# A second-half front computed inside the last batch of the first half, with extra matmuls in TensorE's waits

### What is the reference?

```
x = x + layernorm(attn_block(layernorm(x)))       # first half
x = x + layernorm(ffn_block(layernorm(x)))        # second half

def attn_block(x):      # x (8, 512, 128), 16 heads of 8
    xn = rmsnorm(x) * norm1_w;  q, k, v = xn @ wq, xn @ wk, xn @ wv
    idx_scores = sum_h wI * relu(qI @ kI.T)                  # 4 index heads of 64
    mask = causal & top_k(idx_scores, 64)
    x = x + softmax(where(mask, q @ k.T / sqrt(8), NEG)) @ v @ wo
    xn2 = rmsnorm(x) * norm2_w
    wdense = top-2 of softmax(xn2 @ gate_w), renormalised    # 4 experts
    return x + sum_e wdense[e] * (gelu(xn2 @ w1[e] + b1[e]) @ w2[e] + b2[e])   # width 512

def ffn_block(h):       # 8 experts of width 336
    probs = softmax(h @ router_w.T)
    a_h = gelu(h @ actor_w1.T + actor_b1)                    # width 50
    k = argmax(clip(a_h @ actor_w2.T + actor_b2, -30, 30)) + 1      # 1 to 6
    scores = where(rank(probs) < k, probs, 0)
    return sum_e scores[e] * ((silu(h @ gate_w[e].T) * (h @ up_w[e].T)) @ down_w[e].T)
```

### Which lines change?

Three things are done. First, the front of the second half for batch 0 moves from between the halves into the last batch of the first half: normalisation, transpose, split, router and ranks into its attention, actor and expert weights into its expert stretch. Second, the splits of the gate and up weights move into that expert stretch, in thirds, on ScalarE and VectorE; the down weights are split behind the last expert product, on ScalarE and VectorE in place of GpSimd. Third, `keep_busy` issues products of constants whose results are overwritten: 4 behind the transpose of `xm` in every batch with a next one (6 in the last), 8 ahead of the first expert sum, 2, 3 and 3 ahead of the next three, and 14 ahead of the transpose of `xm` in the last batch.

```diff
@@ sync
             sp.wait_ge(split_done.sem, split_done.at(NB - 1, NSPLIT))
+            sp.wait_ge(bad_ready.sem, bad_ready.at(NB - 1, NT))
             for n, (src, cols, _, _) in enumerate(SPLIT2):
                 sp.dma_start(stage2[:, n, 0:cols], src).then_inc(weights2_in[n].sem, 16)
@@ shared
+        N3 = N2 // 3
+        thirds = [(s, c) for c in range(3) for s in range(2)]
+        part2 = lambda s, c: (stage2[:, s, N3 * P * c:N3 * P * (c + 1)], SPLIT2[s][2][:, N3 * P * c:N3 * P * (c + 1)],
+                              SPLIT2[s][3][:, N3 * P * c:N3 * P * (c + 1)])
@@ gpsimd, body
+                if not ahead:
+                    power(rsx, vex, NT, var2_ready, 1, rstd2_ready)
+                    nc.gpsimd.memset(wT2[:, :, :], 0.0).then_inc(wT2_zero.sem, 1)
@@ gpsimd, between the halves
-            power(rs, ve, NT, var2_ready, 1, rstd2_ready)
-            nc.gpsimd.memset(wT2[:, :, :], 0.0).then_inc(wT2_zero.sem, 1)
-            pool.wait_ge(weights2_hi.sem, len(SPLIT2) + 1)
-            nc.gpsimd.tensor_tensor(SPLIT2[2][3], stage2[:, 2, :], SPLIT2[2][2].bitcast(F32), ALU.subtract)\
-                .then_inc(staged2_used.sem, 1)
@@ scalar, body
+                if not ahead:
+                    act.wait_ge(split_ps.sem, split_ps.at(b, NSPLIT))
+                    nc.scalar.copy(ra_hi[:, :], sm2[:, 0:C_AB1]).then_inc(weights2_hi.sem, 1)
...
                     group_out(b, g)
+                    if not ahead and g == 2:
+                        front_route(0)
...
+                    if not ahead and n == 3:
+                        front_actor(0)
+                    if not ahead and n == 8:
+                        act.wait_ge(weights2_in[0].sem, 16)
+                        act.wait_ge(weights2_in[1].sem, 16)
+                    if not ahead and 8 <= n < 8 + len(thirds):
+                        src, hi, _ = part2(*thirds[n - 8])
+                        nc.scalar.copy(hi, src).then_inc(weights2_hi.sem, 1)
+                    if not ahead and n == N1 - 1:
+                        act.wait_ge(wT2_zero.sem, 1)
+                        front_weights(0, 0)
@@ scalar, between the halves
-            act.wait_ge(ff_ps.sem, NB)
-            for n, (_, cols, hi, _) in enumerate(SPLIT2):
-                if n == 1:
-                    act.wait_ge(xmid_done.sem, NB)
-                    nc.scalar.copy(ra_hi[:, :], sm2[:, 0:C_AB1]).then_inc(weights2_hi.sem, 1)
-                act.wait_ge(weights2_in[n].sem, 16)
-                nc.scalar.copy(hi, stage2[:, n, 0:cols]).then_inc(weights2_hi.sem, 1)
-            act.wait_ge(consts2_in.sem, 16)
-            act.wait_ge(wT2_zero.sem, 1)
+            act.wait_ge(down_done.sem, down_done.at(NB - 1, N1))
+            act.wait_ge(weights2_in[2].sem, 16)
+            nc.scalar.copy(SPLIT2[2][2], stage2[:, 2, :]).then_inc(weights2_hi.sem, 1)
...
-            front_actor(0)
-            front_route(0)
-            front_weights(0, 0)
             blocks(0, 0, False, True)
@@ vector
+            def weights2_low(s, c):
+                dve.wait_ge(weights2_hi.sem, 2 + thirds.index((s, c)))
+                src, hi, lo = part2(s, c)
+                nc.vector.tensor_tensor(lo, src, hi.bitcast(F32), ALU.subtract).then_inc(weights2_lo.sem, 1)
...
                 row_max(b, 1)
+                if not ahead:
+                    front_stats(0, mvx, vex)
+                    dve.wait_ge(weights2_hi.sem, 1)
+                    nc.vector.tensor_tensor(ra_lo[:, :], sm2[:, 0:C_AB1], ra_hi[:, :].bitcast(F32), ALU.subtract)\
+                      .then_inc(weights2_lo.sem, 1)
                 for g in range(G):
                     if ahead:
                         rank_keys(b + 1, g)
+                    elif g == 1:
+                        front_split(0, 0)
+                    elif g == 2:
+                        front_route(0)
+                    elif g == 3:
+                        front_probs(0)
+                        front_rank(0)
...
+                    if not ahead and g == 0:
+                        front_norm(0, mvx, rsx)
                     normalise(b, g)
...
                 expert_out(b, 0)
+                if not ahead:
+                    front_actor(0)
+                    front_scores(0)
                 expert_out(b, 1)
+                if not ahead:
+                    for s, c in thirds[0:2]:
+                        weights2_low(s, c)
                 expert_out(b, 2)
+                if not ahead:
+                    for s, c in thirds[2:6]:
+                        weights2_low(s, c)
...
             add_experts(NB - 1)
             tail_stats(NB - 1)
+            dve.wait_ge(weights2_hi.sem, 2 + len(thirds))
+            nc.vector.tensor_tensor(SPLIT2[2][3], stage2[:, 2, :], SPLIT2[2][2].bitcast(F32), ALU.subtract)\
+              .then_inc(weights2_lo.sem, 1)
             tail_out(NB - 1)
-            front_stats(0)
-            front_norm(0)
-            weights2_low(0, 0)
-            dve.wait_ge(weights2_hi.sem, 2)
-            nc.vector.tensor_tensor(ra_lo[:, :], sm2[:, 0:C_AB1], ra_hi[:, :].bitcast(F32), ALU.subtract)\
-              .then_inc(weights2_lo.sem, 1)
-            front_split(0, 0)
-            weights2_low(1, 2)
-            front_route(0)
-            front_actor(0)
-            front_probs(0)
-            front_rank(0)
-            front_scores(0)
@@ tensor
+            def keep_busy(dst, count):
+                for _ in range(count):
+                    nc.tensor.matmul(dst, w1_hi[:, 0:P], w1_hi[:, 0:T], start=True, stop=True)
...
+            def front_router(b):
+                pe.wait_ge(weights2_lo.sem, 1)
+                pe.wait_ge(hT_ready.sem, hT_ready.at(b, 1))
+                for i in range(NT):
+                    t = slice(P * i, P * i + P)
+                    last = product(V[:, 1, E2 * i:E2 * i + E2], ht_hi[:, 0, t], ht_lo[:, 0, t], ra_hi[:, C_RW:C_RW + E2],
+                                   ra_lo[:, C_RW:C_RW + E2])
+                last.then_inc(rt_ps.sem, 1)
+
+            def front_actions(b):
+                pe.wait_ge(ah_ready.sem, ah_ready.at(b, 1))
+                for i in range(NT):
+                    last = nc.tensor.matmul(V[:, 1, 64 + MAX_K * i:64 + MAX_K * (i + 1)], ah_sb[0:64, P * i:P * i + P],
+                                            sm2[0:64, C_AW2:C_AW2 + MAX_K], start=True, stop=True)
+                last.then_inc(act_ps.sem, 1)
...
                     soft_scores(b, g)
...
+                    if not ahead and g == 0:
+                        front_transpose(0)
+                    if not ahead and g == 1:
+                        front_router(0)
                     out_transpose(b, g)
...
+                if not ahead:
+                    pe.wait_ge(exp_ready.sem, exp_ready.at(b, NEXP))
+                    keep_busy(S[:, 0, :], 14)
                 pe.wait_ge(xm_ready.sem, xm_ready.at(b, 1))
                 transposed(M0, lambda i: xm[:, i, :], ident[:, :]).then_inc(xmT_ps.sem, 1)
                 if ahead:
                     key_query(b + 1, NSPLIT - 2)
+                if ahead:
+                    pe.wait_ge(split_done.sem, split_done.at(b + 1, HI + 1))
+                keep_busy(S[:, 0, :], 4 if ahead else 6)
                 pe.wait_ge(xmT_ready.sem, xmT_ready.at(b, 1))
...
+                    if n == 0:
+                        keep_busy(expert_bank(0), 8)
+                    elif n <= 3:
+                        pe.wait_ge(h_ready.sem, h_ready.at(b, n + 1))
+                        keep_busy(S[:, n % LAG1, :], (2, 3, 3)[n - 1])
                     pe.wait_ge(lo_ready.sem, lo_ready.at(b, n + 1))
...
+                    if not ahead and n == 1:
+                        pe.wait_ge(lg2_ready.sem, 1)
+                        front_actor(0, 0)
+                    if not ahead and n == 4:
+                        front_actions(0)
+                    if not ahead and n == 12:
+                        front_weights(0)
@@ tensor, blocks
+                        if not tail and n == LAG:
+                            pe.wait_ge(weights2_lo.sem, 2 + len(thirds))
                         expert_sum(b, par, n - LAG)
...
             pe.wait_ge(consts2_in.sem, 16)
-            pe.wait_ge(weights2_lo.sem, 1)
-            front_transpose(0)
-            front_actor(0, 0)
-            front_logits(0, 0)
-            front_weights(0)
-            pe.wait_ge(staged2_used.sem, 3)
+            pe.wait_ge(weights2_lo.sem, 1 + len(thirds))
             blocks(0, 0, False, True)
```

More of the change, by code:

```diff
@@ L144, in build @@
             sig("eo_done", E1), sig("ff_ps"), sig("ff_added"), sig("var1_ready"), sig("rstd1_ready"), sig("xmid_done"))
-        consts2_in, staged2_used, weights2_hi, weights2_lo = (
-            sig("consts2_in"), sig("staged2_used"), sig("weights2_hi"), sig("weights2_lo"))
+        consts2_in, weights2_hi, weights2_lo = sig("consts2_in"), sig("weights2_hi"), sig("weights2_lo")
         wT2_zero = sig("wT2_zero")
```

(153 more changed lines are left out.)

49 lines of the change are left out of this document (removed).

### Where does the old version spend its time?

One profiled execution on the slowest core, in us unless ns is written; L12 is line 12 of the kernel. 1 busy time (PEld: TensorE's weight loads), 2 busy tenths in 40 slices (PEclk: granted clock), 3 DMA queues, 4 the chain that ended last, 5 costly groups with the idle time before them and its releaser, 6 DMA issues.

```text
span 1594.8 us, 20944 instructions
## 1 busy us (share of the span) xinstructions
PE 1359.9 (85%) x7105; PEld 917.3 (58%) x7184; DVE 1191.8 (75%) x2639; ACT 800.6 (50%) x1390; POOL 445.8 (28%) x356
## 2 busy tenths in 40 slices
PE   4378898998988988989889898876599999999997
PEld 3244565565564465466456465444477677776775
DVE  5878878878878977987886886423677977887775
ACT  3114654564573574564464464346255455555553
POOL 2000140050050041032023014005345644554554
PEclk9679999999999989999999999978699999999999
DMA  4000000000000000000000002000000000000000
GB/s 147 13 1 14 11 4 15 3 12 8 8 14 8 8 14 8 8 14 1 15 14 1 15 12 107 14 1 11 1 1 7 8 1 7 8 1 7 8 7 7
DMA packets 14954, 22.50 MB, mean 14 GB/s; under 512 B 7040, under 2 KB 7808, under 8 KB 14208
## 3 DMA queue, kind: packets, MB, share of 16 engines
q1 hardware_dynamic: 14848, 21.16, 4.5%
HBM read 10.39 MB, written 2.10 MB: 8 GB/s over the span
## 4 chain that ended last, share of the span: by engine, by line
PE 41%; DVE 36%; issue 7%; ACT 6%; POOL 4%; DMA 3%; SPq 2%; DVEq 0%; POOLq 0%; ACTq 0%
DVE nm L791 6%; DVE sc_sb L774 4%; PE S L1118 4%; PE S L1219 4%; DVE m L772 4%; PE S L1120 4%; PE S L1119 4%; PE S L1218 4%; DVE gu_sb L1058 3%; PE V L1118 3%; POOL h_lo L390 3%; DVE sc_sb L760 3%; PE S L1251 3%; DVE hs_sb L1066 2%; PE S L1252 2%
## 5 line engine op out<-in xcount | busy, mean ns | idle before, releaser
L413 POOL TENSOR_TENSOR h_lo<-hs_sb,h_hi 128x512 fp32r<-128x512 f32 x168 | 219.7, 1308 | 227.7 <-ACT h_hi L624 226.4
L491 ACT ACTIVATE scratch<-S 128x1024 f32<-128x1024 f32 (+3 forms) x256 | 174.6, 702 | 196.1 <-PE S L1252 193.2
L791 DVE TENSOR_REDUCE nm<-S 128x2 f32<-128x256 f32 (+3 forms) x256 | 201.6, 820 | 61.2 <-PE S L1219 59.3
L390 POOL TENSOR_TENSOR h_lo<-scratch,h_hi 128x512 fp32r<-128x512 f32 x128 | 164.8, 1299 | 131.6 <-ACT scratch L534 130.2
L1219 PE MATMUL S<-k_g,q_m 128*128 128x384 f32 (+3 forms) x512 | 191.0, 458 | 9.3 <-DVE nm L791 9.3
L1218 PE MATMUL S<-bad,nbig 128*128 128x128 bf16 (+3 forms) x488 | 152.8, 326 | 42.1 <-DVE nm L791 19.8
L1058 DVE TENSOR_TENSOR gu_sb<-sg_sb,S 128x512 f32<-128x512 f32 x168 | 114.8, 683 | 95.0 <-PE S L1120 57.3
L1252 PE MATMUL S<-q_m,k_g 128*128 128x256 f32 (+3 forms) x512 | 180.1, 430 | 0.0
L382 POOL TENSOR_TENSOR ve<-ms,rms_eps 128x4 f32<-128x4 f32 x8 | 1.6, 198 | 561.2 <-ACT aoT L519 561.2
L1251 PE MATMUL S<-badT,nbig 128*128 128x256 bf16 (+3 forms) x496 | 144.0, 306 | 13.1 <-DVE nm L791 8.2
L624 ACT CAST h_hi<-hs_sb 128x512 fp32r<-128x512 f32 x168 | 103.5, 616 | 100.1 <-DVE hs_sb L1066 96.9
(11 more groups left out here) (244 smaller groups left out, 3142.5 us busy)
## 6 DMA issues: line engine op xcount, KB each, us to landing
q_m<-q_g SPq DMA_DIRECT2D x128, 64.0 KB, 2.0
x_all<-in_x SPq DMA_DIRECT2D x8, 256.0 KB, 2.7
scratch<-in_w SPq DMA_DIRECT2D x2, 1024.0 KB, 6.0
q_m<-nmT SPq DMA_DIRECT2D x128, 2.0 KB, 1.7
out<-yout SPq DMA_DIRECT2D x8, 256.0 KB, 2.0
stage<-in_gate SPq DMA_DIRECT2D x1, 1344.0 KB, 6.1
stage<-in_up SPq DMA_DIRECT2D x1, 1344.0 KB, 8.7
stage<-in_down SPq DMA_DIRECT2D x1, 1344.0 KB, 11.4
```

Of the source, the lines that this page charges most:

```text
L390: nc.gpsimd.tensor_tensor(h_lo[:, n % HR, :], h_sb[:, n % HR, :], h_hi[:, n % HR, :].bitcast(F32), ALU.subtract).then_inc(lo_ready.sem, 1)
L413: nc.gpsimd.tensor_tensor(h2_lo[:, r, :], hs_sb[:, r, :], h2_hi[:, r, :].bitcast(F32), ALU.subtract).then_inc(lo2_ready.sem, 1)
L491: nc.scalar.activation(probs[:, e % 4, :, 0:w], S[:, 2 * p:2 * p + 2, 0:w], ACT.Exp, scale=SCALE)\
L791: nc.vector.tensor_reduce(nm[:, g, i, 2 * p:2 * p + 2], S[:, 2 * p:2 * p + 2, 0:n_i], AX.X, ALU.max, negate=True).then_inc(max_done.sem, 1)
```

### What were the times without the change?

| what | value |
| --- | --- |
| time, median of 3 runs | 1589.86 us (1588.74 to 1593.81) |
| the profiled execution's own time | 1596.63 us |
| its span in the profile | 1594.8 us |
| TensorE (PE) busy | 1359.9 us, 85% |
| VectorE (DVE) busy | 1191.8 us, 75% |
| ScalarE (ACT) busy | 800.6 us, 50% |
| GpSimd (POOL) busy | 445.8 us, 28% |
| mean granted TensorE clock | 0.931 of full speed |
| chain of waits, shares of the span | PE 41%, DVE 36%, issue 7%, ACT 6%, POOL 4% |

### What happened to the run time?

The kernel now needs 1.3% less time.

The changed kernel took 1570.28 us (median of 4, 1566.88 to 1571.24) against 1589.3 us: a ratio of 0.9874, with a 95% interval of 0.9846 to 0.9902. Timed once more, it gave 0.9877 (0.9848 to 0.9905). It is 1.3% faster, about 19 us.

A forecast was written before the change was run, and what follows sets the result against it. TensorE was taken to stand almost still for 38 us between the halves; about 21 us from the gap after the last batch's cost, plus 4 us from constant products, gave 25 us and 1565 us, range 1550 to 1578 us.

The forecast's parts named there:

- the gap between the halves: Between last expert matmul and first gate matmul, 38 us: first gate product comes some 25 us earlier, at about 1115 us.
- the constant products: At each batch's expert stretch entry: clock kept at 2.4 GHz, 0.5 us gained a batch, 4 us in all.
- this term: Between the halves: one down-weight split, 2.95 us on VectorE, stands ahead of the addition to x_all.
- The cost inside the last batch: Last batch: 3 us for ScalarE work finding no idle time in the expert stretch, 1 to 2 us in attention.
- the small products in attention: Attention of the last batch: the added small products cost 1 to 2 us.
- the one that was counted: Lower clock at expert stretch entry: 512-column matmuls last 0.63 us there, 0.39 us once the clock is back.
- The strongest rival: Eight batches: 20 constant products each outlast waits by 3 us, 24 us in all, ending at 1599 us; slower 0.03.
- that of the moves: Gap and last batch together: 25 us gained between the halves, less the last batch's cost, leaves about 21 us.

### Why was the prediction right in direction and time, and where its sum was off?

The prediction was 1565 us, 25 us faster, as the sum of about 25 us from the gap between the halves, 4 us lost again inside the last batch, and 4 us from the constant products. The kernel took 1570.3 us, 19 us less than before.

**The main cause.** The kernel is faster because TensorE no longer stands almost still for 38 us between the halves. The time from the last expert matmul to the first gate matmul fell from 38.1 to 14.6 us, while everything from the first gate matmul on took 454.4 us before and 454.3 us after. With the constant products left out, and only the moves made, the kernel still took 1575.0 us, 16 us below the 1591.0 us of the kernel before timed beside it; the constant products account for the other 3 to 5 us.

**The gap: right in its cause and its end, 2 us too short.** The prediction said that the chain of addition to x_all, selector load and first gate product would remain, and gain 25 us; that leaves a gap of 12.4 us. It was 14.6 us and ends on just that wait. Three sizes differ. The load took 3.2 us from the end of the addition to the first gate product, not 2 us; the profile of the kernel before already had 3.2 us for this load. The chain up to GpSimd's power, an instruction of the last normalisation, took 1.2 us longer (5.8 us from the last expert matmul, 4.6 us before). And the split of the down weights, charged with its 2.95 us as a turn in VectorE's queue, cost 2.6 us by another path: the power beside it took 3.65 us, where it had taken 1.01 us. Both lines are of the kernel before: the load with its size and the us to its landing, and the power in the timeline.

```profile
esel<-in_cexp SPq DMA_DIRECT2D x1, 416.0 KB, 3.2
...
1106.95 1.01 POOL L376 TENSOR_TENSOR rs<-ve,mhalf 128x4 f32<-128x4 f32 x1 [5.63 <-DVE ve L823]
```

That this term came out nearly right is luck. Part of it is the queue after all: the split ended at 1104.64 us and the normalisation on VectorE could not start before that, so by this estimate the slow power accounts for the 0.90 us that VectorE stood idle behind it, and the place of the split for the rest. With the addition put ahead of the split the power took 1.01 us and the gap was 11.1 us. Both instructions read two tensors from SBUF. The Trainium skill, in "SBUF — State Buffer", section "Who interferes with whom", says that a VectorE instruction with two SBUF inputs contends with a GpSimd instruction that reads SBUF; the traces agree, as the same power waited out the 2.95 us split and did not without it.

**The cost inside the last batch: mis-sized.** The prediction charged 3 us in the expert stretch, on ScalarE. The stretch, from GpSimd's addition of `rms_eps` in the last batch to its last expert matmul, grew from 38.7 to 43.2 us, and to 44.9 us in a second profile: 4.5 to 6 us. Even that is too little, since 38.7 us hold an entry at the lower clock, which the constant products take away: added alone to the kernel before, they made it 37.2 us. ScalarE was busy for 5.00 of 5 us in a window of the stretch, as the prediction argued. What it left out is that the weight splits, cut into thirds, run on VectorE beside GpSimd's work on the expert blocks, and the two engines slow each other: of the six thirds of 896 elements five took 2.05 to 2.22 us and one, with GpSimd idle, 1.08 us; GpSimd's mean rose from 1306 to 1382 ns, and the waits of TensorE for it from 1.6 to 4.6 us. GpSimd's last instruction of the stretch, and the last two thirds on VectorE:

```profile
1092.91 2.11 POOL L397 TENSOR_TENSOR h_lo<-scratch,h_hi 128x512 fp32r<-128x512 f32 x1
...
1093.83 2.15 DVE L914 TENSOR_TENSOR gate_lo<-stage,gate_hi 128x896 fp32r<-128x896 f32 x1
...
1095.90 1.08 DVE L914 TENSOR_TENSOR up_lo<-stage,up_hi 128x896 fp32r<-128x896 f32 x1
```

How much of the longer stretch is ScalarE's full load and how much these two engines' wasn't separated. With the splits back between the halves the stretch took 39.1 us and the kernel 1563.7 us, faster than the changed one. So the move of the front earned the gain, and the move of the weight splits lost some. Two kernels that both make the addition to x_all ahead of the low split of the down weights, one with the gate and up splits in thirds and one with them between the halves, took 1567.4 and 1563.7 us: by the medians the thirds cost 3.7 us, though the intervals overlap. The 1 to 2 us charged for the small products in attention don't show: from the addition of `rms_eps` in the seventh batch to that in the eighth the two profiles of the kernel before took 122.5 and 119.1 us, and those of the changed kernel 118.3 and 120.4 us, a scatter that would hide them.

**The constant products: right in kind, and worth 3 to 5 us on top of the moves.** The prediction said 4 us in all, with the clock held up at the entry of the expert stretch. Taken from the changed kernel they cost 3 to 5 us, with intervals that overlap. Added alone to the kernel before they gained 7.4 us (ratio 0.9955, 0.9926 to 0.9985), of which a part may lie in a gap that was 5.6 us shorter in their profile, though none of them stands in it; and they took 1.5 us off the last expert stretch, which in the changed kernel took 43.2 us with and without them. A batch took 126.2 to 127.0 us without them and 125.3 to 126.1 us with them, in eight profiles. More of the clock's falls went than the one that was counted: in one batch without them five windows of 4 us read 0.77, 0.80, 0.57, 0.74 and 0.83, and the same windows with them 1.00. At the entry of the expert stretch this holds in all profiles: over the 25 us behind the addition of `rms_eps`, in the first seven batches of the eight profiles, the clock was 0.80 to 0.93 in 21 batches without them and 1.00 in 35 with them. In attention, 45 to 65 us behind it, it was 0.91 in 18 of the 21, and still in 14 of the 35. The strongest rival, products at the lower clock that outlast the waits, did not happen: this line of the trace of the changed kernel gives their least, median and greatest duration in ns (the other 64 took 387 to 398).

```profile
L1149 PE MATMUL S<-w_hi x112: 388/395/499, 185.4 to 1070.7; 128*128 128x512 f32 x112
```

The Trainium skill, in "TensorE: Matmul & The Clock Gate", section "What's actually happening", says that the lower clock is the default and that activity releases it; the traces agree, since matmuls that nobody reads kept it at 1.00 in those 35 entries.

**Where the sum was off.** By the median times the moves alone gained 16 us, where the prediction had 21, and the constant products 3 to 5 us on top, where it had 4. So the term that came out small is that of the moves, 25 us from the gap less 4 us lost. The profiles do not show where: cut at the same marks, the first pair (before, changed) differs by 29.9 us, with 10.8 us less up to the last expert stretch, 4.5 us more in it and 23.5 us less in the gap; the second pair differs by 22.9 us, with 8.0 us less, 6.0 us more, 24.8 us less and 3.9 us more from the first gate matmul on. The medians differ by 19.0 and 17.6 us. What the profiles have beyond that lies mostly in the kernel before: its two profiled executions took 1596.6 and 1595.1 us, 4 to 7 us above its medians of 1589 to 1591, while those of the changed kernel took 1566.9 and 1572.3 us, 3.4 us below and 0.9 us above theirs. The prediction took a gap out of a long execution and laid it on the median. Where the kernel before loses those microseconds isn't settled. A candidate is the 5.93 us of a subtraction of 136 elements, which waited for GpSimd's split in both profiles of the kernel before, and took 0.29 us in the profile with the constant products alone; that the kernel before ever runs without this wait is not shown.

### What carries over to other kernels?

Work in front of a stage can be moved into the idle time of the stage before it, but a move is charged by what it lands beside, not by its own duration alone. VectorE subtractions of two SBUF tensors took twice their time here beside GpSimd's work, in a stretch where TensorE waited for GpSimd; two such splits of 5.9 us together, placed where a DMA load of 3.2 us had to be waited for anyway, cost 2.6 us. When a chain through another engine's result remains between two stages, put that chain ahead of the bulk work on each engine: here the gap fell from 14.6 to 11.1 us. And compare the profiled execution's own time with the median before a long wait in it is counted in full.

### What did the runs show of the hardware that was not expected?

- A VectorE subtraction of 128x136 elements took 0.29 us in one execution and 5.93 us in two others, with the same instructions around it. In all three, GpSimd's split had been issued during VectorE's `gate_lo`; what differed was which of the two waiting instructions ran first when that ended.
- The 20 constant products of a batch, some 4.8 us of TensorE time at 0.24 us each from start to start, kept the granted clock at 1.00 where they stand in every batch, and made its falls some 35 us later, in attention, rarer, though none was added there: 14 of 35 batches with them against 18 of 21 without. Why isn't shown.
